# The token shift's copy between partitions, issued as two transfers of 112 and 15 tokens

## The diff under test

The one transfer of 127 partitions by four runs of 256 bytes (508 runs) is issued as two: the source partitions 0 to 111 (448 runs), then 112 to 126 (60 runs). Each adds 16 to the same semaphore, and the statistics wait for 32 a quad where they waited for 16. Bytes, runs and places are the same.

```diff
+SHIFT_PARTS = [(0, 112), (112, 15)]
...
-                sp.dma_start(xsh[1:P, :, E:P], xr[0:P - 1, s, E:P]).then_inc(f_shifted, 16)
+                for t, n in SHIFT_PARTS:
+                    sp.dma_start(xsh[t + 1:t + 1 + n, :, E:P], xr[t:t + n, s, E:P]).then_inc(f_shifted, 16)
...
             def ffn_stats(f):
-                dve.wait_ge(f_shifted, 16 * (f + 1))
+                dve.wait_ge(f_shifted, 16 * len(SHIFT_PARTS) * (f + 1))
```

## What the kernel has to compute

```python
def shift_tokens(t):
    a, s = jnp.split(t, 2, -1)
    s = jnp.pad(s, ((0, 0), (1, 0), (0, 0)))[:, :-1]
    return jnp.concatenate([a, s], -1)
...
def ffn_layer(x, g, bln, W1, b1, W2, b2):
    mu = x.mean(-1, keepdims=True)
    var = ((x - mu) ** 2).mean(-1, keepdims=True)
    xn = (x - mu) / jnp.sqrt(var + 1e-05) * g + bln
    hg = xn @ W1 + b1
    a, gate = jnp.split(hg, 2, -1)
    return a * jax.nn.gelu(gate, approximate=False) @ W2 + b2
...
for i in range(DEPTH):
    x = attn_layer(shift_tokens(x), Wqkv[i], q_scale[i], k_scale[i], Wo[i]) + x
    x = ffn_layer(shift_tokens(x), ln_g[i], ln_b[i], W1[i], b1[i], W2[i], b2[i]) + x
```

## Where the time went without the edit

| what | value |
|---|---|
| median of 3 runs | 1831.56 us (1831.5 to 1836.7) |
| the profiled execution's own time | 1836.35 us |
| its span | 1834.6 us |
| TensorE matmul busy | 1702.5 us (93%) |
| VectorE busy | 1604.0 us (87%) |
| GpSimd busy | 1533.9 us (84%) |
| ScalarE busy | 1416.7 us (77%) |
| shift transfer `xsh<-xr`, line 265 | 24 times, 127 KB each |
| store `out<-x`, line 290 | 4 times, 256 KB each, median 2.9 us from issue to landing |
| context load `ctx<-ctx_in` (120 partitions) | 4 times, 240 KB each, median 4.5 us |

### Profiler output for the unedited kernel

How to read it: one execution, slowest core, us unless ns; L and a number is a source line. 1 busy time by engine, 2 the same in 40 slices (tenths; PEclk the granted TensorE clock), 3 DMA queues, 4 the chain that set the end, 5 groups by cost and what they waited for, 6 DMA issues and landing times.

```text
span 1834.6 us, 39770 instructions
## 1 busy us (share of the span) xinstructions
PE 1702.5 (93%) x14065; PEld 1372.6 (75%) x14256; DVE 1604.0 (87%) x2852; ACT 1416.7 (77%) x4889; POOL 1533.9 (84%) x2056
## 2 busy tenths in 40 slices
PE   6589999999999999999999999999999999999995
PEld 4468777787787777787777877877777777778774
DVE  4588898998998989989989999989899899899982
ACT  3278878878788787787797787887877887978872
POOL 2489988898988988988989888889888889898870
PEclk9599999999999999999999999999999999999997
DMA  3000010000010000001000001000001000000000
GB/s 114 2 1 3 3 46 2 4 17 1 8 46 1 4 17 1 8 3 44 4 1 17 8 1 46 5 1 17 4 5 46 3 2 16 1 8 4 1 4 26
DMA packets 24154, 25.38 MB, mean 14 GB/s; under 512 B 13795, under 2 KB 21654, under 8 KB 23190
## 3 DMA queue, kind: packets, MB, share of 16 engines
q1 hardware_dynamic: 23958, 22.83, 4.1%
HBM read 18.65 MB, written 1.05 MB: 11 GB/s over the span
## 4 chain that ended last, share of the span: by engine, by line
PE 71%; DVE 19%; ACT 3%; issue 3%; POOL 3%; DMA 1%; SPq 0%; POOLq 0%; DVEq 0%
PE ps L410 9%; PE ps L382 8%; PE ps L402 7%; PE ps L369 7%; PE ps L390 7%; PE ps L362 7%; PE ps L364 5%; PE ps L363 5%; DVE xh L975 4%; PE ps L377 3%; PE ps L441 3%; DVE ss L905 2%; DVE t L920 2%; DVE t L922 2%; ACT pr L620 2%
## 5 line engine op out<-in xcount | busy, mean ns | idle before, releaser
L620 ACT ACTIVATE pr<-ps,nmax 128x128 f32<-128x128 f32 x1536 | 549.2, 389 | 28.2 <-DVE nmax L939 25.4
L743 POOL TENSOR_TENSOR t<-t 128x512 f32<-128x512 f32 x384 | 500.4, 1303 | 75.7 <-DVE t L922 75.7
L777 POOL TENSOR_TENSOR pr<-pr,rsum 128x512 f32<-128x512 f32 x384 | 406.5, 1059 | 22.8 <-DVE rsum L946 22.1
L765 POOL TENSOR_TENSOR t<-t,rn 128x512 f32<-128x512 f32 x384 | 402.5, 1048 | 21.8
L620 ACT ACTIVATION_READ_ACCUMULATOR pr<-ps,nmax 128x1 f32 x1536 | 352.4, 229 | 0.0
L585 ACT ACTIVATE sq<-ps 128x512 f32<-128x512 f32 x384 | 235.4, 613 | 116.0 <-PE ps L364 112.1
L920 DVE TENSOR_TENSOR t<-ps,rope 128x512 f32<-128x512 f32 x384 | 262.3, 683 | 42.0 <-ACT sq L585 37.5
L362 PE MATMUL ps<-w_hi,xt_hi 128*128 128x512 f32 x576 | 280.1, 486 | 14.3 <-DVE t L922 10.0
L369 PE MATMUL ps<-consts,t 128*128 128x128 f32 x1536 | 239.1, 278 | 29.4 <-ACT qT L612 26.1
L922 DVE TENSOR_TENSOR t<-ps,rope 128x512 f32<-128x512 f32 x384 | 260.5, 678 | 0.0
L905 DVE TENSOR_REDUCE ss<-sq 128x8 f32<-128x512 f32 x384 | 252.0, 677 | 3.6 <-ACT sq L585 2.6
(11 more groups left out here) (121 smaller groups left out, 2879.0 us busy)
## 6 DMA issues: line engine op xcount, KB each, us to landing
wqkv<-wqkv_in SPq DMA_DIRECT2D x6, 1536.0 KB, 12.3
wo<-wo_in SPq DMA_DIRECT2D x6, 512.0 KB, 9.6
xsh<-xr SPq DMA_DIRECT2D x24, 127.0 KB
w<-w_in SPq DMA_DIRECT2D x6, 342.0 KB, 7.5
w<-w_in SPq DMA_DIRECT2D x6, 172.5 KB
x<-x_in SPq DMA_DIRECT2D x4, 256.0 KB, 4.9
out<-x SPq DMA_DIRECT2D x4, 256.0 KB, 2.9
ctx<-ctx_in SPq DMA_DIRECT2D x4, 240.0 KB, 4.5
```

The source lines that it names most:

```text
L620: i = A(pr[:, g, k, :], ps[:, S_BANK[odd], k * P:(k + 1) * P], ACT.Exp, bias=nmax[:, h2, odd, k:k + 1], accum_out=psums[:, h2, odd, k:k + 1])
L743: G.tensor_tensor(t1[:, c, :], t1[:, c, :], t2[:, c, :], ALU.add).then_inc(qk_added[c], 1)
L765: G.tensor_tensor(w, w, rn[:, par(u), h2, a, :].unsqueeze(2).broadcast_to([P, 8, E]), ALU.mult).then_inc(done, 1)
L777: G.tensor_tensor(w, w, rsum[:, g // 2, g % 2, :].unsqueeze(2).broadcast_to([P, 4, P]), ALU.mult).then_inc(pr_ready[g], 1)
```

## On the chip

The kernel needs nearly the same time, 0.36% less.

The changed kernel takes 1829.49 us (median of 8 runs, 1824.69 to 1830.49), the kernel before 1836.8 us (median of 8 runs beside it, 1831.5 to 1837.84). The ratio of the two means (1829.1 and 1835.7 us) is 0.9964 with a 95% interval of 0.995 to 0.9977, a gain of about 6.6 us; the two medians lie 7.3 us apart. The times of each kernel spread over some 6 us and lie mostly in the upper part of that: of the 8 runs of before two took 1831.5 us and six took 1836.1 to 1837.8 us; the median of 1831.56 us that stands ahead of the prediction came from three runs, two of which were those.

The account below looks back on a forecast made before the run. TensorE, VectorE and GpSimd were taken to set the pace through most of the run, with the last quad's shift exposed at the end. 1831.56 less 6.1 us for its landing, nothing for the other 23, gave 1825.4 us, range 1822.5 to 1829.0.

Parts of the forecast that it names:

- the other 23 transfers are hidden: All shifts before the last quad's: only one of 24 is waited for, so splitting the others gains nothing.
- everything after the last one is a single chain: Last quad, from its shift's landing to the store: a microsecond off the landing is a microsecond off the end.
- 112 and 15 would spread: The two shift parts: they spread over DMA engines as the stores do, the first moving in under 0.5 us.
- The term of the landing: Last quad's shift: second part issued 0.64 us later, landing 2.3 us after; 2.9 to 3.1 us instead of 9.1, minus 6.1.
- One term of the working: The unsplit shift transfer: 127 KB at 18 GB/s take about 7.1 us, leaving about 2.0 us as fixed cost.
- The step on TensorE's clock: Last quad: clock has fallen to half by 1806, transposes start near 1808, so the feed-forward still starts at half clock.
- the number that the sum started from: Whole kernel before the change: 1831.56 us, from which 6.1 us was taken to give 1825.4 us.

## Review

### Why the prediction was right on the change and wrong on the time

**The measured gain, about 6.6 us (ratio 0.9964, interval 0.995 to 0.9977), comes from the last quad's shift: VectorE waited 2.8 us for it where it had waited 9.2 us.** With only the last quad's transfer split the ratio was 0.9968; with all the others split and the last one left whole it was 1.0002. The prediction said that the other 23 transfers are hidden and that everything after the last one is a single chain, and both held.

**Why it lands sooner: how many DMA engines share the partitions.** The prediction read from the share of 0.08 and the 18 GB/s that 127 partitions run on about one of 16 engines, and that 112 and 15 would spread. Split after 113 partitions instead of 112, so again in two transfers, the share stayed at 0.08, the wait was 8.5 us and the ratio 1.0004. With another split in each layer, 112, 64, 96, 120 and 100 partitions were quick, and 113 and 31 ran at 17 to 18 GB/s once under way. The Trainium skill, on the page "DMA: Bandwidth & Descriptors", section "Why a DMA increments its semaphore by 16 and not by 1", says that a transfer issued by SyncE runs on the largest number of engines up to 16 that divides the sizes of the slowest dimension on both sides, and names 127 partitions as a case of one engine. The traces agree: 127, 113 and 31 partitions ran at a share of 0.07 to 0.08, and the layer split at 112 reached 0.91 in half a microsecond.

**The term of the landing was right in size.** Expected were 2.9 to 3.1 us, made of 0.64 us for the first part's issue and 2.3 us for the second part; measured were 2.8 us, 0.62 and 2.1. Minus 6.1 us was forecast, and the wait fell by 6.4 us (9.2 to 2.8). One term of the working was slightly off: 127 partitions are 130,048 bytes, which take 7.2 us at 18 GB/s and not 7.1 us; nothing hangs on it.

**The step on TensorE's clock was right.** It was to fall to half in spite of the shorter pause, and it did: 0.58 granted between 1805 and 1806 us, with the transposes at 1807.72. The last quad's feed-forward began at half clock as before, and in that part the clock moved the time between these two traces by no more than 0.4 us (9.73 against 9.34 us, below).

**What failed is the number that the sum started from, and with it a range with no room for the spread of the kernel before.** The prediction took 6.1 us off 1831.56 us, the median of three runs, and so arrived at 1825.4 us with a range of 1822.5 to 1829.0 us; measured were 1829.49 us. The kernel before has times from 1830.6 to 1837.8 us, and the three runs held two from the low end. Over eight runs its median is 1836.8 us, and 1836.8 less 6.1 us is 1830.7 us, 1.2 us from the measured time. The profiled execution itself, at 1836.35 us, stood in the table, 4.8 us above the median, and so did the highest of the three, 1836.7 us; the two together called for a range of 1825 to 1831 us at least.

**Where that spread comes from, as far as it was shown.** For one place an experiment shows that it is TensorE's granted clock; for two others the traces fit that without proving it. There are seven traces, those of before and after and of the five variants that were run. From the first shift's issue to the last one's they need 1622.4 to 1624.1 us (before 1623.73, after 1623.64), a difference of 1.6 us that was not followed up. The other places are these:

- In the cross-attention the first transposes of the layers start between 69.1 and 72.7 us. In the three traces whose clock stood at 1.00 from 20 to 35 us they start at 69.1 to 70.6 us, in the four with 0.77 to 0.89 there at 70.9 to 72.7 us. That fits the clock, but no run changed it there, and the very first matrix product already starts anywhere from 11.9 to 13.0 us.
- From those to the first shift it takes 106.8 us in the trace of before, with the clock at 0.50 from 100 to 104 us, and 104.2 us in the one with 113+14 partitions, with the clock at 1.00 from 98 to 104 us. Nine more matrix products put into the two gaps ahead of that stretch kept the clock at 1.00 and gave 104.3 us, so the difference is the clock's: 2.1 us in the trace of after, 2.6 us in that of before, and 1.5 us in the one with all but the last shift split (105.7 us). The kernel's median did not move measurably by it, 1828.71 against 1829.49 us; in its trace the other two places were no quicker (71.6 us, and 9.97 us in the last quad against 9.34 us).
- In the last quad, from the first matrix product of the feed-forward to the last group takes 9.73 us in the trace of before (1817.70 to 1827.43), 9.34 us in that of after (1811.19 to 1820.53), and 8.02 us in the one with all but the last shift split (1817.52 to 1825.54), which has the long wait as before has. All seven lie between 8.0 and 10.0 us. Rows of before, then of the one with 8.02 us:

```profile
1817.70 0.74 PE L423 MATMUL ps<-xhT_hi,w_hi 128*114 128x512 f32 x1 [2.38 <-DVE xhT_lo L989]
...
1827.43 2.94 PE L441 MATMUL ps<-w,hT 115*128 115x128 f32 x24 [0.84 <-DVE hT L995]
```

```profile
1817.52 0.74 PE L429 MATMUL ps<-xhT_hi,w_hi 128*114 128x512 f32 x1 [2.38 <-DVE xhT_lo L995]
...
1825.54 2.94 PE L447 MATMUL ps<-w,hT 115*128 115x128 f32 x24 [0.84 <-DVE hT L1001]
```

The granted clock is the last number but two of these rows, again first before:

```profile
1825.00:1826.00 1.00, 1.00 (x4) 0.72 (x3) 0.54 (x2) 0.00 (x1) 0.00 (x0) 0.50 0.00 0
1826.00:1827.00 1.00, 0.59 (x2) 0.07 (x1) 0.70 (x2) 0.00 (x0) 0.00 (x0) 0.91 0.00 0
```

```profile
1820.00:1821.00 1.00, 0.40 (x1) 0.00 (x0) 0.00 (x0) 0.56 (x1) 0.00 (x0) 0.65 0.54 162
1821.00:1822.00 1.00, 0.82 (x4) 0.66 (x5) 0.00 (x0) 0.12 (x1) 0.00 (x0) 1.00 0.00 0
```

In the trace with 8.02 us the clock is back at 1.00 by 1821 us, 3.5 us after the first of these products; in the trace of before it stayed at 0.50 until about 1826 us, 8.3 us after. The same work before it, the same pause (10.9 and 10.8 us), and the clock returns at another time. The Trainium skill says on the page "TensorE: Matmul & The Clock Gate", section "What's actually happening", that the point at which the clock changes varies, by ±500 ns; these two returns, counted from the first product, differ by 4.8 us, which is more.

One trace comes from the low end, the one with another split in each layer (1824.4 us). Its span is 5.1 us shorter than that of after. Of these, 1.8 us lie ahead of the first transposes, 1.8 us between them and the first shift, 0.3 us between the shifts and 1.4 us in the last quad's products; a wait that was 0.2 us longer takes some back. So a run at the low end was quicker in all three places at once. No trace of before comes from its low end.

The 6.9 us between the two profiled spans (1834.6 and 1827.7 us) add up from three terms: 6.35 us from the wait (9.15 to 2.80), 0.39 us from the clock's sooner return in the last quad, and 0.16 us from the place of the last issue.

### What to carry to other kernels

Look at the number of partitions of a transfer before its size: here 508 runs of 256 bytes from 127 partitions took 9.1 us at a DMA share of 0.08, and the same runs cut into 112 and 15 partitions took 2.8 us. Cut a shifted copy so that both parts spread, and count the gain only where a row says that an engine waited, which was once in 24 times. And before a difference is taken from a median of a few runs, set that median beside the profiled execution's own time: where they are 4.8 us apart and the change is worth 6, the base decides whether the forecast time is met.

### What the runs showed that had not been expected

A transfer on one engine holds up what is issued behind it, and even the issuing itself. The loads of the next layer's projection weights landed in a median of 12.3 us before and in 6.5 us after. Behind a shift in one transfer of 127 partitions such a load's issue took 6.21 us; behind one of 112 and 15, 0.34 us (the medians of six are 6.21 and 0.36 us). First the kernel before, then after:

```profile
246.79 0.65 SPq L265 DMA_DIRECT2D xsh<-xr  x1
247.68 6.21 SPq L235 DMA_DIRECT2D wqkv<-wqkv_in  x1
253.95 0.41 SPq L250 DMA_DIRECT2D w<-w_in  x1
```

```profile
248.52 0.34 SPq L237 DMA_DIRECT2D wqkv<-wqkv_in  x1
248.92 1.33 SPq L252 DMA_DIRECT2D w<-w_in  x1
```

With the parts cut at 113 and 14 the loads landed in 6.4 us, and it was the issue of the 14 partitions, right behind the 113, that took up to 5.75 us. Nothing waited for that load here, so it was worth nothing: with every shift split but the last the ratio was 1.0002. In a kernel that needs such weights at once, the 127 partitions of one small transfer would cost the load behind it about 6 us, by an estimate from the two medians, 12.3 and 6.5 us.
